# Pair dots of a recommendation tower laid out of two Gram banks at once

### What is the reference?

```python
e = stack([tbl_f[ids[:, f]] for f in range(26)], axis=1)          # (512, 26, 128)
combined = concatenate([dense[:, None, :], e], axis=1)             # (512, 27, 128)
dots = einsum('bnd,bmd->bnm', combined, combined)[:, I, J]         # the 351 pairs above the diagonal
h = concatenate([dense, dots, dense], axis=1)                      # (512, 607)
h = maximum(h @ W_top1 + b_top1, 0)                                # 512 wide
h = maximum(h @ W_top2 + b_top2, 0)                                # 256 wide
y = h @ W_top3
```

### What was edited?

The two Gram banks become one PSUM tensor of two banks, and each copy takes the cells of both halves, 16 samples from either bank, so that one quadrant of `pair_dots` (32 samples) is written at once. `lay_under` waits for both banks of the tile and then issues 16 copies instead of 32; `lay_over` issues 16 instead of 32. The Gram products of a tile still wait until all of the tile before has been laid.

```diff
-        gram = [bank(f"gram{i}") for i in range(2)]
+        gram = ctx.enter_context(nc.psum_tensor("gram", [P, 2, 512], F32))
...
-        def gram_cells(h, q, first, many):
-            return gram[h][Q * q:Q * q + Q, 0:HALF * N].rearrange("k (p c) -> k c p", c=N)[:, first:first + many, :]
-        def dot_cells(h, q, g, first, many):
-            return pair_dots[Q * g:Q * g + Q, first:first + many, Q * q + HALF * h:Q * q + HALF * h + HALF]
+        def gram_cells(q, first, many):
+            return gram[Q * q:Q * q + Q, :, 0:HALF * N].rearrange("k h (p c) -> k c h p", c=N)[:, first:first + many]
+        def dot_cells(q, g, first, many):
+            return pair_dots[Q * g:Q * g + Q, first:first + many, Q * q:Q * q + Q].rearrange("k j (h p) -> k j h p", h=2)
...
             def lay_over(t):
-                for h in range(2):
-                    for q in range(NQ):
-                        dve.wait_ge(laid_under, (t * 2 + h) * NQ + q + 1)
-                        for g in range(NQ):
-                            j, w = int(g == 0), quadrant_slots(g)
-                            rows_over = over[Q * g:Q * g + Q, j:w].rearrange("k (j o) -> k j o", o=1)
-                            last = dve.copy_predicated(dot_cells(h, q, g, j, w - j),
-                                                       rows_over.to_broadcast([Q, w - j, HALF]),
-                                                       gram_cells(h, q, RUN * g + j - 1, w - j))
-                    last.then_inc(laid_over_all, 1)
+                for q in range(NQ):
+                    dve.wait_ge(laid_under, t * NQ + q + 1)
+                    for g in range(NQ):
+                        j, w = int(g == 0), quadrant_slots(g)
+                        rows_over = over[Q * g:Q * g + Q, j:w].rearrange("k (j h o) -> k j h o", h=1, o=1)
+                        last = dve.copy_predicated(dot_cells(q, g, j, w - j),
+                                                   rows_over.to_broadcast([Q, w - j, 2, HALF]),
+                                                   gram_cells(q, RUN * g + j - 1, w - j))
+                last.then_inc(laid_over_all, 1)
...
             def lay_under(t):
-                for h in range(2):
-                    act.wait_ge(gram_done, t * 2 + h + 1)
-                    for q in range(NQ):
-                        for g in range(NQ):
-                            w = quadrant_slots(g)
-                            last = copy(dot_cells(h, q, g, 0, w), gram_cells(h, q, FOLD + RUN * g, w))
-                        last.then_inc(laid_under, 1)
+                act.wait_ge(gram_done, t * 2 + 2)
+                for q in range(NQ):
+                    for g in range(NQ):
+                        w = quadrant_slots(g)
+                        last = copy(dot_cells(q, g, 0, w), gram_cells(q, FOLD + RUN * g, w))
+                    last.then_inc(laid_under, 1)
...
-                    pe.wait_ge(laid_over_all, t * 2)
+                    pe.wait_ge(laid_over_all, t)
...
-                pe.wait_ge(laid_over_all, t * 2 + 2)
+                pe.wait_ge(laid_over_all, t + 1)
```

More of the change, by code:

```diff
@@ L292, in _ @@
             dve.memset(one[:, :], 1.0).then_inc(minus_row_made, 1)
-            dve.memset(gram[0][:, 0:HALF * N], 0.0).then_inc(grams_cleared, 1)
+            dve.memset(gram[:, 0, 0:HALF * N], 0.0).then_inc(grams_cleared, 1)
             dve.wait_ge(ident_made, 1)
             dve.tensor_copy(ident16[:, :], ident[:, :]).then_inc(ident16_made, 1)
-            dve.memset(gram[1][:, 0:HALF * N], 0.0).then_inc(grams_cleared, 1)
+            dve.memset(gram[:, 1, 0:HALF * N], 0.0).then_inc(grams_cleared, 1)
             dve.wait_ge(row_int_made, 2)
@@ L514, in grams @@
                         p = Q * q + HALF * h + m
-                        last = pe.matmul(gram[h][Q * q:Q * q + N, m * N:(m + 1) * N],
+                        last = pe.matmul(gram[Q * q:Q * q + N, h, m * N:(m + 1) * N],
                                          vecs[:, t, p, :], vecs[:, t, p, :], start=True, stop=True)
```

### What did one profiled run look like?

The page is one execution under the profiler, slowest core; times in us unless marked ns, Lnnn a source line. Parts: engine busy times, 40 slices in busy tenths (PEclk is TensorE's granted clock), DMA queues, the critical chain, the costliest instruction groups (busy, mean ns, idle before and its releaser), DMA issues.

```text
span 123.9 us, 3839 instructions
## 1 busy us (share of the span) xinstructions
PE 96.5 (78%) x1551; PEld 81.5 (66%) x1551; DVE 80.5 (65%) x246; ACT 80.7 (65%) x209; POOL 74.3 (60%) x77
## 2 busy tenths in 40 slices
PE   4939887969794984694859999869997489746993
PEld 4837566848683663573759888758887469635890
DVE  5075395766939782909999743998529984499311
ACT  4072769999999755749599534994339955399111
POOL 3887887887788887878878787878787300000000
PEclk9999999999999999769999999999999999999999
DMA  1665554646443566772212121222121100000000
GB/s 40 172 169 181 195 189 163 214 161 206 157 167 127 149 210 157 198 197 61 68 49 64 42 67 49 64 48 64 45 66 49 46 0 5 5 5 0 0 0 1
DMA packets 6423, 11.92 MB, mean 96 GB/s; under 512 B 2643, under 2 KB 3155, under 8 KB 6406
## 3 DMA queue, kind: packets, MB, share of 16 engines
q1 hardware_dynamic: 4198, 7.16, 17.6%
q0 software_dynamic: 2208, 4.53, 14.4%
HBM read 11.68 MB, written 0.00 MB: 94 GB/s over the span
## 4 chain that ended last, share of the span: by engine, by line
DMA 27%; DVE 23%; ACT 23%; PE 20%; issue 5%; SPq 0%; DVEq 0%; ACTq 0%
DMA table<-in_tbl_dram 27%; ACT pair_dots L369 11%; DVE pair_dots L340 11%; PE acc L532 10%; ACT high L369 4%; ACT vecs L369 4%; PE gram L515 4%; DVE onehot L316 4%; DVE vecs L280 4%; DVE low L312 4%; PE turned L499 3%; PE top L548 2%; PE top L556 1%; ACT distance L404 1%; ACT h L435 1%
## 5 line engine op out<-in xcount | busy, mean ns | idle before, releaser
L268 POOL DMA_INDIRECT rows<-in_tbl_dram,ids_sb x69 | 73.4, 1064 | 22.0 <-issue 20.7
L481 PE MATMUL top<-onehot,high 125*128 125x512 f32 (+1 forms) x74 | 31.7, 428 | 10.9 <-DVE onehot L316 10.9
L369 ACT ACTIVATE pair_dots<-gram 32x64 f32<-32x64 f32 (+1 forms) x128 | 26.6, 208 | 12.0 <-PE gram L515 10.2
L340 DVE COPY_PREDICATED pair_dots<-over,gram 32x64 f32<-32x64 int32 (+2 forms) x128 | 27.0, 211 | 7.8 <-ACT pair_dots L369 6.0
L481 PE MATMUL top<-onehot,low 125*128 125x512 f32 (+1 forms) x74 | 30.8, 416 | 0.0
L316 DVE TENSOR_SCALAR onehot<-wanted,row 125x512 fp32r<-125x512 f16 (+1 forms) x65 | 26.1, 472 | 0.0
L481 PEld LDWEIGHTS top<-onehot,high 125*128 125x128 f32 x74 | 15.4, 209 | 15.5 <-issue 8.6
L312 DVE TENSOR_TENSOR low<-table,high 125x1024 fp32r<-125x1024 f32 (+2 forms) x10 | 11.5, 1151 | 20.2 <-ACT high L369 18.2
L369 ACT ACTIVATE high<-table 125x1024 fp32r<-125x1024 f32 (+2 forms) x10 | 10.0, 1004 | 15.0 <-DMA table<-in_tbl_dram 15.0
L515 PE MATMUL gram<-vecs 128*27 128x27 f32 x1024 | 12.9, 193 | 7.4 <-issue 6.0
L515 PEld LDWEIGHTS gram<-vecs 128*27 128x27 f32 x1024 | 10.9, 104 | 9.7 <-issue 8.8
(11 more groups left out here) (34 smaller groups left out, 54.1 us busy)
## 6 DMA issues: line engine op xcount, KB each, us to landing
table<-in_tbl_dram SPq DMA_DIRECT2D x7, 500.0 KB
rows<-in_tbl_dram,ids_sb POOLq DMA_INDIRECT x69, 5.1
w_pair<-pair_weights SPq DMA_DIRECT2D x4, 256.0 KB, 8.3
table<-in_tbl_dram SPq DMA_DIRECT2D x1, 625.0 KB
w_sb<-in_W_top_dram SPq DMA_DIRECT2D x1, 512.0 KB, 7.8
table<-in_tbl_dram SPq DMA_DIRECT2D x2, 250.0 KB
dense_sb<-in_r_dense_features_dram SPq DMA_DIRECT2D x1, 256.0 KB, 11.6
w_dense<-in_W_top_dram SPq DMA_DIRECT2D x1, 256.0 KB, 4.1
```

Source lines behind the costliest of these rows:

```text
L268: pool.indirect_dma_start(out=rows[:, t, n, :], out_offset=None, in_=tables[f], in_offset=bass.IndirectOffsetOnAxis(ap=ids_sb[:, t, f:f + ...
L340: last = dve.copy_predicated(dot_cells(h, q, g, j, w - j), rows_over.to_broadcast([Q, w - j, HALF]), gram_cells(h, q, RUN * g + j - 1, w - j))
L369: return act.activation(dst, src, ACT.Copy)
L481: last = pe.matmul(picked[m % 2][:, 0:width[m]], part[:, m % 2, c * P:(c + 1) * P], chunk_rows(m, c), start=(c == 0 and part is high), sto ...
```

### What were the times without the change?

| | us |
|---|---|
| median of 3 runs | 127.21 (125.4 to 127.36) |
| span of the profiled execution | 123.9 |
| TensorE busy, matmuls | 96.5 (78%) |
| VectorE busy | 80.5 (65%) |
| ScalarE busy | 80.7 (65%) |
| ScalarE copies into `pair_dots`, 128 of them | 26.6 busy, 208 ns each |
| VectorE predicated copies into `pair_dots`, 128 of them | 27.0 busy, 211 ns each |
| Gram products, 1,024 of them | 12.9 busy |

### What was expected?

It took the layout between Gram and pair products, on the path four times, as the bound: each tile loses 3.1 to 3.4 us and wins 2.5, four tiles some 2 us later, so 129.0 us, range 126.6 to 131.4.

### Faster or slower?

Slower: a run takes 3.5% more time than it did.

The changed kernel takes 131.01 us (130.35 to 132.6, 4 runs), the kernel before 127.28 us beside it. The ratio is 1.0348, with a 95% interval of 1.0284 to 1.0413: slower. The span of the profiled execution is 128.5 us, against 123.9 before. The profiled execution is the shortest of each kernel's runs (130.35 and 125.4 us); the spans lie 4.6 us apart, the medians 3.7.

A forecast was written before the change was run, and what follows sets the result against it.

The forecast's parts named there:

- A copy of 128 elements costs about 271 ns: ScalarE's layout copies: 0.9 ns per element, from 187 ns for 32 and 215 for 64; at 359 ns, near 132 us.
- The layout is 2.5 us shorter in each tile: ScalarE's copies and VectorE's last quadrant in each tile: 5.4 us after the change, 7.95 before.
- The start is 3.1 to 3.4 us later in each tile: ScalarE's first copy waits for bank 1: 3.1 us later in the second tile, 3.4 in the last, others alike.
- Each tile ends 0.6 to 0.9 us later, and four tiles some 2 us: Balance per tile: the later start loses 3.1 to 3.4 us, the shorter layout wins 2.5.
- TensorE's own products take as long as before: TensorE's products around the layout: the forecast states no change in their time and gives no size.
- The other side: Last tile's Gram products: 2.20 us stop falls elsewhere, tile ends 1.3 us earlier; with another such tile near 126 us.

### Why was the prediction right about the direction and wrong about the size?

The changed kernel took 131.01 us beside 127.28. The main cause of the slowdown is the wait for both Gram banks. It puts off the first copy by 13.4 us over the four tiles, while halving the number of copies makes the layout itself only 10.2 us shorter: 3.2 us lost. TensorE's lower clock in two tiles adds some 2.0 us, and the trace's earlier start takes off 0.5: 4.6 us between the spans, 3.7 between the medians. With that wait put into the old kernel alone the time rose from 126.61 to 144.18 us; with the merged instructions kept, the Gram products reordered by quadrants and ScalarE allowed to start after half of a tile's products, the time fell to 122.5 us, below the old kernel. So the merged instructions win, and the wait loses more.

- *A copy of 128 elements costs about 271 ns, not the 359 ns of a ScalarE instruction over 128 partitions.* Right: 268 ns. Extrapolating between two sizes of the same form was better than taking the nearest size of another form. 16 copies took 4.28 us, forecast 4.3.
- *The layout is 2.5 us shorter in each tile.* Right in three tiles (2.50, 2.51 and 2.50 us from the first copy to the first pair product). In the first the layout itself, up to VectorE's last copy, took 2.7 us less, but the pair products gained only 2.06 us, since there they waited for TensorE's own earlier work, at the lower clock, and not for the layout.
- *The start is 3.1 to 3.4 us later in each tile.* Nearly: 3.23, 3.14, 3.42 and 3.59 us, 13.4 us in all. It read the second and the last tile and held that the other two look alike; the old trace has 3.15 us between the banks in the first and 2.90 in the third.
- *Each tile ends 0.6 to 0.9 us later, and four tiles some 2 us.* This is the step that failed, first by its own arithmetic: four times 0.6 to 0.9 is 2.4 to 3.6 us, which was rounded down to 2, and the time was then set only 1.8 us up. Measured in the traces, the later start and the shorter layout cost 13.4 - 10.2 = 3.2 us, inside the forecast's own 2.4 to 3.6.
- *TensorE's own products take as long as before* (not said, but the sum has no term for them). This was the term that was missing. TensorE idles while the layout runs, and with the later layout it idled longer ahead of the last tile's small products, 1.93 us in place of 1.26: the granted clock was 0.50 for the first 2.4 us of the last pair products, which took 5.19 us in place of 3.84. With 28 products that nothing reads put into that stretch they took 3.84 us again, and the kernel 129.09 us. The lower clock in the first tile cost another 0.64 us.
- *The other side: TensorE's stop inside bank 1 could fall elsewhere.* It did not: 2.20 us before and 2.30 after, behind the same 229th product.

The Trainium skill (TensorE: Matmul & The Clock Gate, Part 1) says that the array runs throttled unless recent activity releases it, and that where it changes varies from run to run. The runs agree with both: in the changed kernel's trace the clock fell near the end of a stretch of 2.6 us with 0.78 us of work, and the mean granted clock of its four runs goes from 0.907 to 0.947. Where the clock falls is not foretold by the idle stretch alone: in that trace it fell in the last tile and not in the third, and in the third when the last was filled.

In the first tile the Gram products ran at a clock of 0.50 in the changed kernel and at 1.00 in the old one. TensorE's work ahead of them is the same; it happened to idle 4.14 us there, against 1.80. The old kernel with the wait alone, which differs from the old one only behind that place, idled 5.60 us, and its clock was 0.50 there too. Whether this first dip belongs to the change at all stays open; it was not tried by itself. A sign that it does not: seven other runs of the old kernel have mean granted clocks of 0.919 to 0.973, and the traced one 0.986, so the exception may be that trace.

### What carries over to other kernels?

Merging the instructions of two stages' buffers also merges what they wait for. Price both: the fixed part of an instruction that is saved, and the time from the first buffer's completion to the last one's, which comes onto the path if the consumer was working under the producer. If the producer's order is free, cut its halves along the axis that the merged instruction doesn't span (quadrants instead of banks in this kernel). Here that kept the saving and gave back the overlap (122.5 us), at the price of Gram products that took 2.10 us for 128 in place of 1.81. And where TensorE's wait grows by microseconds, count what its work behind the wait costs at the lower clock too.

### What did the runs show of the hardware that was not expected?

- TensorE's stop in the last tile's Gram products stood behind the same product, the 229th of 256, in all five traces, with nothing in the profile that it waited for: 2.20 us in the old kernel, 2.30 in the changed one, 2.40 in the old one with the wait alone, 1.92 in the changed one with the added products and 1.55 with the products ordered by quadrant pairs. The place stayed, the length varied; what the stop is, no run shows.
- The clock fell near the end of a stretch of 2.6 us in which TensorE was busy for 0.78 us with four products whose weights are one column. The idle piece ahead of them was 1.93 us; at the same place in the kernel before it was 1.26 us, and the clock stayed at 1.00. The length of that piece does not decide it: in the third tile of the same trace it was 2.03 us, and the clock stayed at 1.00 through the pair products behind it.
- TensorE wrote quadrants 2 and 3 of both banks while ScalarE read quadrants 0 and 1 of them, and the copies took 269 ns as against 268 ns without that overlap. The Trainium skill (PSUM — Partial Sum Buffer, "PSUM bank collisions raise a hardware error") says that engines clash on one bank only within a quadrant; the copies' unchanged time goes with that, but no run here put two engines into one quadrant of a bank, so the clash itself is not shown.
